# Attention and mixture of experts on one core: the scatters of the routed rows spread between accumulating DMAs, nine DMA tiles in odd halves, w2 moved two slots

## The edit

- Each routed row carries a token number and the number of its first expert as floats, so both scatters write the same data; which of the two results it is, is worked out in `experts`, where GpSimd has two small operations for a tile in place of one. Nothing is rewritten between the two scatters of a chunk.
- The eight scatters of a chunk are issued in the even half behind it, one behind each accumulating DMA, instead of four at the end of the odd half and four in a row in the even one.
- Odd halves have nine DMA tiles for eight (the last has eight, at other places). The steps of the routing lie at other tiles (rank at 26 for 22, for one), and the rows are normalised and the gates computed in the half behind.
- The chunk of x for the residual gets a place of its own (shared with `att` and `dens`), so its load waits for the turned attention output and no longer for scatters.
- GpSimd makes its constants after the fifth DMA tile of the first half, not ahead of the first.
- Behind the attention, seven of the sixteen splits of w1 and w3 stand between the steps of the last chunk, for four. w2 is loaded two slots ahead of its split place for one, so ScalarE may be two slots ahead of VectorE.
- The two results of a token lie next to each other in DRAM, and `combine` reads them in 8 DMAs for 16.

```diff
-        N2 = (2 * E + 1) * HK * C
+        N2 = (2 * E + AHEAD) * HK * C
...
-    AT_STAT, AT_AGGR, AT_ROOT, AT_LOGIT, AT_EXP, AT_FIRST, AT_SECOND, AT_COUNT = 0, 3, 7, 10, 15, 14, 17, 20
-    AT_RANK, AT_ROW, AT_SLOT = 22, 24, 27
-
-    AT_AGAIN = 7
-
-
-    DMA_TILES = (3, 7, 10, 14, 17, 20, 24, 27)
+    AT_STAT, AT_AGGR, AT_ROOT, AT_LOGIT, AT_FIRST, AT_EXP, AT_SECOND, AT_COUNT = 0, 3, 6, 9, 13, 16, 17, 20
+    AT_RANK, AT_SLOT = 26, 28
+
+    AT_ROW, AT_GATE = 0, 3
+
+
+
     PIECES = 2
     PH = HALF // PIECES
-    ND = len(DMA_TILES)
-    VH = NT - ND - 1
     LG = E + C
 
+    def dma_tiles(hf):
+        if hf == LAST:
+            return (3, 6, 9, 12, 15, 18, 21, 24)
+        return (3, 6, 9, 13, 16, 19, 22, 25, 28) if hf % 2 else (3, 7, 10, 14, 17, 20, 24, 27)
...
-        xres_of = [xn_at[:, 0:CK * W].rearrange("p (k w) -> p k w", k=CK)] * (NW - 1) + [Q8[:, 0].rearrange("p j w -> p (j w)").bitcast(F32).rearrange("p (k w) -> p k w", k=CK)]
-        att, dens = of_late(W), of_late(W)
+
+
+        att_dens = of_late(CK * W)
+        att, dens = att_dens[:, 0:W], att_dens[:, W:]
+        xres_of = [att_dens.rearrange("p (k w) -> p k w", k=CK)] * (NW - 1) + [Q8[:, 0].rearrange("p j w -> p (j w)").bitcast(F32).rearrange("p (k w) -> p k w", k=CK)]
...
-                sp.wait_ge(cst, 8)
-                sp.dma_start(heads[:, :, C:XW].bitcast(I32), spares).then_inc(pads, 16)
-                sp.wait_ge(xn_clear, 1)
-                load_x(0)
+                sp.wait_ge(csts, 6)
+                sp.dma_start(heads[:, :, C:XW], spares).then_inc(pads, 16)
                 for n in range(NW):
                     if n:
-                        if n > 1:
-
-                            sp.wait_ge(scat1, 16 * TW * (n - 1))
-                            load_x(n - 1)
+                        sp.wait_ge(att_t, 2 * n)
+                        load_x(n - 1)
...
-                def scatter(n, i):
-
-                    g.wait_ge(again if i else placed, n + 1)
-                    if n == 0:
-                        g.wait_ge(pads, 32)
-                    for t in range(TW):
-                        g.indirect_dma_start(xrows[:, :], bass.IndirectOffsetOnAxis(slot[:, i, t:t + 1], 0), xn[:, t], None).then_inc(scat1 if i else scat0, 16)
-
-                g.wait_ge(laid, NW * 12 * 16)
-                g.memset(x1s[:, 0, 0:C], 0.0).then_inc(cleared, 1)
-                for i in range(3):
-                    g.wait_ge(dumped[i], 16)
-                g.wait_ge(q_first, 16 * 3 * HALF)
-                g.wait_ge(q_in[1], 16 * 3 * HALF)
-                g.iota(revi[:], pattern=[[-1, E]], base=E, channel_multiplier=0).then_inc(cst, 1)
-                g.iota(firsti[:], pattern=[[CAPR, E]], base=P, channel_multiplier=0).then_inc(cst, 1)
-                g.iota(rowi[:], pattern=[[0, 1]], base=0, channel_multiplier=1).then_inc(cst, 1)
-                g.iota(places[:], pattern=[[S, 2], [P, NT]], base=1, channel_multiplier=1).then_inc(cst, 1)
-                g.iota(spares, pattern=[[P, E + 1], [0, XW - C]], base=1 + 2 * S, channel_multiplier=1).then_inc(cst, 1)
-                g.memset(before[:], 0.0).then_inc(cst, 1)
-                g.wait_ge(cst, 6)
-                g.affine_select(out=before[:], in_=before[:], compare_op=ALU.is_ge, fill=1.0, base=0,
-                                pattern=[[-1, P]], channel_multiplier=1).then_inc(cst, 1)
-                g.memset(cm[:, 0, :], 0.0).then_inc(cst, 1)
-                g.memset(xn_at, 0.0).then_inc(xn_clear, 1)
+                def scatter(n, k):
+
+                    if k == 0:
+                        g.wait_ge(placed, n + 1)
+                        g.wait_ge(slotted, n + 1)
+                        if n == 0:
+                            g.wait_ge(pads, 32)
+                    t, i = k % TW, k // TW
+                    g.indirect_dma_start(xrows[:, :], bass.IndirectOffsetOnAxis(slot[:, i, t:t + 1], 0), xn[:, t], None).then_inc(scat, 16)
+
+                def constants():
...
+                    for i in range(3):
+                        g.wait_ge(dumped[i], 16)
+                    g.wait_ge(q_first, 16 * 3 * HALF)
+                    g.wait_ge(q_in[1], 16 * 3 * HALF)
+                    g.wait_ge(laid, NW * 12 * 16)
+                    g.memset(x1s[:, 0, 0:C], 0.0).then_inc(cleared, 1)
...
-                        if k == 2 and hf >= 4 and hf % 2 == 0:
-                            scatter(hf // 2 - 2, 1)
-                    if routed(hf) is not None:
-                        scatter(routed(hf), 0)
+                        if hf == 0 and k == 4:
+                            constants()
+                        if hf >= 4 and hf % 2 == 0 and k:
+                            scatter(hf // 2 - 2, k - 1)
                     if hf < LAST:
-                        g.wait_ge(v_sum, VH * (hf + 1))
+                        g.wait_ge(v_sum, VH[hf + 1])
                         for a in range(PIECES):
                             part = slice(a * PH, (a + 1) * PH)
-                            g.wait_ge(dma_sum[a], 16 * ND * (hf + 1))
+                            g.wait_ge(dma_sum[a], 16 * ND[hf + 1])
                             g.dma_start(flat(sums[:, hf % 2, part]), flat(dsums[:, part]), accum_op=ALU.add).then_inc(whole, 16)
-                scatter(NW - 2, 1)
+                    if hf >= 4 and hf % 2 == 0:
+                        scatter(hf // 2 - 2, 2 * TW - 1)
                 for a in range(PIECES):
-                    g.wait_ge(dma_sum[a], 16 * HALFS * ND)
+                    g.wait_ge(dma_sum[a], 16 * ND[HALFS])
+                for k in range(2 * TW):
+                    scatter(NW - 2, k)
 
                 g.wait_ge(totalled, HALFS)
-                g.memset(W2X[:, 2::2, HK - 1, :], 0.0).then_inc(padded, 1)
-                scatter(NW - 1, 0)
-                scatter(NW - 1, 1)
-                g.wait_ge(scat0, 16 * NT)
-                g.wait_ge(scat1, 16 * NT)
+                g.memset(W2X[:, 1 + AHEAD::2, HK - 1, :], 0.0).then_inc(padded, 1)
+                for k in range(2 * TW):
+                    scatter(NW - 1, k)
+                g.wait_ge(scat, 16 * 2 * NT)
...
-                    if m:
-                        s.wait_ge(lo2_r, m)
-                    s.activation(W2S[:, m, HI], W2X[:, m + 1], ACT.Copy, scale=wscale[:, 1:2]).then_inc(hi2_r, 1)
+                    if m >= AHEAD:
+                        s.wait_ge(lo2_r, m - AHEAD + 1)
+                    s.activation(W2S[:, m, HI], W2X[:, m + AHEAD], ACT.Copy, scale=wscale[:, 1:2]).then_inc(hi2_r, 1)
...
-                w_hi(0)
-                w_hi(1)
-                w_hi(2)
+                for m in range(4):
+                    w_hi(m)
                 for t in range(TW):
                     x1_copy(NW - 1, t)
+                    if t < TW - 1:
+                        w_hi(4 + t)
                 s.wait_ge(x1_ready, TW * NW)
                 s.dma_start(x1_v[:, (NW - 1) * TW:, :], x1s[:, :, E:E + C]).then_inc(x1_out, 16)
-                w_hi(3)
                 spread_logits(NW - 1)
-                for m in range(4, 2 * E):
+                for m in range(7, 2 * E):
...
+                    if hf and hf % 2 == 0:
+
+                        v.wait_ge(proj_ps, TW * (hf // 2))
                     v.tensor_copy(att, ps[:, bank(hf % 2)]).then_inc(att_copied, 1)
...
                 def rows(n):
                     if n:
-                        v.wait_ge(scat1, 16 * TW * n)
+                        v.wait_ge(scat, 16 * 2 * TW * n)
                     else:
-                        v.wait_ge(pads, 32)
+                        v.wait_ge(xn_clear, 1)
                     for t in range(TW):
                         v.tensor_scalar(xn[:, t, 0:C], x1s[:, t, E:E + C], mv[:, t, 0:1], rs[:, t], ALU.subtract, ALU.mult).then_inc(xn_ready, 1)
+                    chain(v.tensor_copy(xn[:, :, C], places[:, n * TW:(n + 1) * TW]))
+                    v.wait_ge(xn_ready, TW * (n + 1))
+                    v.tensor_copy(xn[:, :, C + 1], top1[:, :, 0]).then_inc(placed, 1)
 
                 def slots(n):
                     v.wait_ge(last_ps, n + 1)
...
                     for i in range(2):
                         chain(v.tensor_tensor(oh[:, i], oh[:, i], ex[:], ALU.mult))
                     chain(v.tensor_reduce(slot_f[:], oh[:], X, ALU.add))
-                    chain(v.tensor_copy(slot[:], slot_f[:]))
+                    if n:
+                        v.wait_ge(scat, 16 * 2 * TW * n)
+                    v.tensor_copy(slot[:], slot_f[:]).then_inc(slotted, 1)
                     chain(v.tensor_tensor(cm[:, 0], cm[:, TW - 1], both[:, TW - 1], ALU.add))
-                    v.wait_ge(xn_ready, TW * (n + 1))
-                    v.tensor_copy(xn[:, :, C:C + 1].bitcast(I32), places[:, 0, n * TW:(n + 1) * TW].rearrange("p (t a) -> p t a", a=1)).then_inc(placed, 1)
-
-                def place_again(n):
-                    v.wait_ge(scat0, 16 * TW * (n + 1))
```

(126 more changed lines are left out.)

12 lines of the change are left out of this document (6 added, 6 removed).

## The program it belongs to

```python
x = x + attention(ln_c(x))            # 8 heads of 32, 4096 x 4096 scores each,
                                      # q and k divided by their norms, a temperature per head
t = x as 4096 tokens of 256
flat = ln_t(t)
probs = softmax(flat @ router_w.T)    # 8 experts
topk_probs, topk_idx = top_k(probs, 2)
topk_probs /= sum(topk_probs) + 1e-9
h = silu(flat @ w1[e].T) * (flat @ w3[e].T)      # 682 hidden
t = t + sum over the two experts of topk_prob * (h @ w2[e].T)
```

## Baseline

| | us |
|---|---|
| time, median of 3 | 1900.86 |
| the three runs | 1900.86, 3517.89, 1896.97 |
| the profiled execution, its time and its span | 1902.04, 1900.3 |
| first and last start of an exponential of the halves (L890) | 187.0, 1266.2 |
| accumulating DMA of 512 KB, issue to landing, median | 5.8 |
| scatter (L662), time on GpSimd and issue to landing, medians | 2.076, 4.5 |
| busy: TensorE, VectorE, ScalarE, GpSimd | 1668.7, 1390.0, 1241.1, 477.5 |

### One profiled run, no edit

How to read it: one execution, slowest core, us unless ns; L and a number is a source line. 1 busy time by engine, 2 the same in 40 slices (tenths; PEclk the granted TensorE clock), 3 DMA queues, 4 the chain that set the end, 5 groups by cost and what they waited for, 6 DMA issues and landing times. The chain is left out here.

```text
span 1900.3 us, 44329 instructions
## 1 busy us (share of the span) xinstructions
PE 1668.7 (88%) x17050; PEld 802.8 (42%) x17051; DVE 1390.0 (73%) x1731; ACT 1241.1 (65%) x1573; POOL 477.5 (25%) x553
## 2 busy tenths in 40 slices
PE   6995799998998999999998999973099999999994
PEld 3542233432332433333333333322067676767661
DVE  3775699899799799799797898886545545554545
ACT  4765799998798899898897998962422222222222
POOL 2110222223324325225234234233011111111110
PEclk8997899999999999999999999985589999999995
DMA  4564888876786786886786878888031111111117
GB/s 147 168 206 97 221 166 158 170 166 145 164 167 150 165 169 142 178 164 158 162 157 155 173 144 175 173 202 309 7 121 40 39 39 45 39 39 41 43 34 268
DMA packets 118441, 261.61 MB, mean 138 GB/s; under 512 B 18062, under 2 KB 63070, under 8 KB 118034
## 3 DMA queue, kind: packets, MB, share of 16 engines
q0 software_dynamic: 51504, 184.69, 45.0%
q1 hardware_dynamic: 66258, 74.28, 12.7%
q10 hardware_dynamic: 528, 0.52, 0.1%
HBM read 71.05 MB, written 31.23 MB: 54 GB/s over the span
## 5 line engine op out<-in xcount | busy, mean ns | idle before, releaser
L890 ACT ACTIVATE r<-ps 128x1024 f32<-128x1024 f32 x732 | 693.5, 1131 | 79.0 <-DMA r<-r 39.4
L1177 DVE TENSOR_TENSOR r<-r 128x2048 f32<-128x2048 f32 x249 | 570.6, 2292 | 80.5 <-ACT r L890 62.9
L736 PE MATMUL ps<-big 98*32 98x512 f16 x8192 | 578.4, 387 | 56.7 <-ACT r L890 24.7
L736 PEld LDWEIGHTS ps<-big 98*32 98x32 f16 x8192 | 193.9, 96 | 552.4 <-issue 255.2
L754 PE MATMUL ps<-r,big 128*32 128x512 f32 x2928 | 384.9, 602 | 0.0
L890 ACT ACTIVATE late<-ps 128x1024 f32<-128x1024 f32 x292 | 285.7, 1133 | 33.2 <-DMA r<-late 20.8
L1345 ACT ACTIVATE r<-ps 128x512 f16<-128x512 f32 (+1 forms) x142 | 61.9, 488 | 342.8 <-PE ps L1297 342.8
L1290 PE MATMUL ps<-big,r 128*128 x1704 | 274.1, 310 | 10.5 <-issue 8.6
L1177 DVE TENSOR_TENSOR r<-r,late 128x2048 f32<-128x2048 f32 x103 | 236.0, 2292 | 31.6 <-ACT late L890 24.0
L693 POOL DMA_DIRECT2D r<-r x164 | 140.5, 865 | 359.4 <-ACT r L890 196.3
L1373 DVE TENSOR_TENSOR r<-ps,r 128x512 f16<-128x512 f32 (+1 forms) x142 | 72.6, 553 | 194.0 <-ACT r L1345 194.0
(11 more groups left out here) (220 smaller groups left out, 1343.2 us busy)
## 6 DMA issues: line engine op xcount, KB each, us to landing
r<-r POOLq DMA_DIRECT2D x218, 512.0 KB, 5.8
r<-late POOLq DMA_DIRECT2D x68, 512.0 KB, 5.7
wst<-in_w POOLq DMA_DIRECT2D x16, 682.0 KB, 6.4
big<-in_w SPq DMA_DIRECT2D x16, 682.0 KB, 14.0
r<-xrows SPq DMA_DIRECT2D x72, 132.0 KB, 2.1
big<-expert_out SPq DMA_DIRECT2D x16, 512.0 KB, 8.9
big<-klx SPq DMA_DIRECT2D x96, 64.0 KB, 2.0
big<-q_dram SPq DMA_DIRECT2D x168, 32.0 KB, 2.0
```

Of the source, the lines that this page charges most:

```text
L736: m = pe.matmul(ps[r * D:(r + 1) * D, score_banks(h) + b], K8[0:KR, f * HALF + j, t * P + r * D:t * P + (r + 1) * D], Q8[0:KR, f, j, :], s ...
L890: s.activation(Pb[i % NP][:, 2 * a:2 * a + 2], ps[:, at:at + 2], ACT.Exp).then_inc(expd, 1)
L1177: v.tensor_tensor(sums[:, hf % 2], sums[:, hf % 2], Pb[i % NP], ALU.add).then_inc(v_sum, 1)
```

## On the chip

The edit saved 4.0% of the run time.

| | before | after |
|---|---|---|
| time, median, us | 1898.91 | 1821.6 (1815.12 to 1826.86) |
| ratio to before, 95% interval | | 0.9595 (0.9551 to 0.9639) |
| span of the profiled execution, us | 1900.3 | 1817.4 |
| busy: TensorE, VectorE, ScalarE, GpSimd, us | 1668.7, 1390.0, 1241.1, 477.5 | 1649.2, 1372.3, 1238.5, 496.9 |

The change took 77 us off the medians and 82.9 us off the two profiled spans. One execution of the kernel before (3517.89 us) was disturbed: the ratio leaves it out, the median of 1898.91 does not, and the other three took 1896.77, 1896.97 and 1900.86 us.

What follows compares the result with a forecast made beforehand. TensorE was taken to set the pace in the halves, losing 51.8 us mostly to ScalarE's waits for accumulating DMAs. Savings of 38 + 7 + 20 + 2 = 67 us gave 1834 us, between 1806 and 1870 us.

Steps and rivals of the forecast that it cites:

- the sum: Whole kernel: 38 us in the halves, 7 at the start, 20 behind the attention, 2 from paired reads; 67 us.
- 38 us of its 51.8 idle us come back: Halves from 401 us on: of TensorE's 51.8 us not busy in 850 us, 38 us were counted back.
- The gain in the halves is that idle time and no more: Halves: the only term counted was 38 us of TensorE's idle time; no change of its busy time was included.
- ScalarE's 51.0 us of waits for accumulating DMAs: Halves: twelve waits, 30.2 + 20.8 us, taken for DMA tiles behind four scatters in a row; spreading removes most.
- The ninth tile's 2.3 us of VectorE in seven halves: Halves: the ninth DMA tile spares VectorE 2.3 us in seven halves, counted inside the 38 us.
- The rank's and x's waits: Halves: waits of 14.8 and 8.0 us shrink by the later rank and freed load, partly overlapping the accumulation waits.
- 7 us at the start from the constants: Start: ScalarE waits 9.1 us for the first accumulation, behind GpSimd's constants; 7 us counted back.
- 20 us behind the attention: Behind the attention: two slots of lead for w2 remove about 15 us; three splits moved into gaps, 5 us.
- 2 us from paired reads in the last stage: Last stage: the paired reads may give 2 us.
- The way to no gain: Halves: accumulations three tiles apart, with scatters behind, fall behind; waits return, only 29 us outside remains, less some, for 1880 us.

Runs made afterwards that it cites:

- the four kernels: The kernel before (1898.91 us); the changed kernel (1821.6 us); that with eight DMA tiles per half (1836.62 us); the kernel before with only the new tiles (1882.62 us).

## Review

### Why the prediction was right, and which step of it failed

The kernel went from about 1899 to 1822 us. The main cause is that the accumulating DMAs, on which ScalarE's exponentials wait for a free buffer, go out in time again: those waits fell from 60.2 to 12.1 us, and the halves gave 59 of the 83 us between the two traces. The largest single part is the order of GpSimd's DMAs: with the scatters put back in two groups of four and all else changed, the kernel took 1843.6 us, 22 us more. Two further parts are nearly as large: the ninth DMA tile in odd halves (1836.6 us without it) and the two-slot lead of w2 (1836.1 us with one slot).

- **The forecast of 1834 us, faster by over 2%**, held in direction, and the time of 1821.6 us lies inside its range; the sum was 67 us and the measured gain 77. In the sum the halves were too small, and the start and the last stage too large.
- **TensorE sets the pace in the halves, and 38 us of its 51.8 idle us come back.** Right, closely: in the thirteen halves from the first routed one on, its idle time fell from 51.8 to 12.1 us, by 39.7.
- **The gain in the halves is that idle time and no more.** This is the step that failed, by being left out: the sum put the change of TensorE's busy time at nothing. The thirteen halves became 54.9 us shorter, because TensorE's busy time for the same work fell too, from 830.3 to 815.0 us, by 15.2. In the odd halves it is plainest: 800 instructions took 61.4 us at a mean granted clock of 0.97 of 2.4 GHz (in part at the lower level, 1.2 GHz) and 59.7 us at 1.00. Busy time times the mean clock of each half gives 814.3 and 812.4 us, so by this estimate the clock accounts for all but 2 of the 15.2 us. The Trainium skill, Perfetto Trace Analysis, Identifying the Most-Contended Engine, says that matmul busy time is no good measure of how near to its limit TensorE is, since matmuls are pipelined. The busy time misled here for another reason, the clock, by 1.6 us in such a half.
- **ScalarE's 51.0 us of waits for accumulating DMAs come from the scatters and mostly go away.** They went away, down to 9.0 us; the cause was half right. Six of the twelve waits, 27.2 us, stood behind the four scatters in mid-half; grouping the scatters again brought back six waits of 31.0 us at that place. The other six, 23.9 us, stood early in the even halves. There the first DMA tile waits for the fold of the half before, the addition of what the DMAs summed to what VectorE summed; the four scatters in front of it made it at most about 0.5 us later, since it also needs VectorE's last addition of the odd half, which had only just ended. With the scatters spread but eight DMA tiles in the odd half they stood at 20.8 us; with nine tiles in the kernel before, at 25.0; with the whole change they sum to 8.1.
- **The ninth tile's 2.3 us of VectorE in seven halves lie inside the 38 us.** Right as to the place, and too little was made of it: no term of the sum rests on it, yet without the ninth tile the changed kernel took 15 us more, and the new tiles alone took 16 us off the kernel before. Inside an odd half VectorE's additions did not hold TensorE back: with eight tiles in the changed kernel the six odd halves took 358.1 us, for 358.8 with nine. VectorE's lateness showed at two other places: at the rank's input, and at the fold, for which ScalarE paid in the even half behind.
- **The rank's and x's waits shrink.** Right: 14.8 us fell out of the list and 8.0 became 4.0. The rank's wait was 2.1 us in each odd half, 12.7 us of the 18.9 that the six gave; the rest of them goes with the clock.
- **7 us at the start from the constants.** The first half gave 7.2 us, the two behind it lost 3.1. The ten operations themselves had taken 2.6 us; GpSimd had stood still for 19.5 us before them, in waits that the program had ahead of them and that now stand behind the fifth DMA tile. No run took this part back. The loss is nearly gone (0.5 us) in the changed kernel with eight tiles, and does not show in the kernel before with nine, so it takes both; why, is open.
- **20 us behind the attention.** Right: 21.0 us. The lead for w2 was put at 15 us, and with one slot again the stretch was 15.7 us longer and the kernel 14.5; the three splits of w1 and w3 moved into gaps were put at 5 us, and 5.3 us are left for them and whatever else moved in that stretch.
- **2 us from paired reads in the last stage.** Wrong, and small: that stage took 55.9 and 56.0 us. The first `combine` operation waited 14.6 us for its data before and 14.7 after: one DMA of 1024 KB that lands in 13.3 us took the place of two of 512 KB in 8.9.
- **The way to no gain, a chain of sums that falls behind with three tiles between accumulations,** did not come about: nine tiles in odd halves left ScalarE's waits at 9.0 us between 380 and 1190 us. GpSimd did wait longer for the DMA before each accumulation (251.2 us over those 810 us, for 179.7 over 850 us before), so the chain now has less room.

Both kinds of DMA stand in GpSimd's row of the trace, 0.85 us for a piece of an accumulation and 1.0 to 3.1 us for a scatter in the halves, and that is why their order matters. The Trainium skill, DMA: Bandwidth & Descriptors, SWDGE vs HWDGE vs iDMA, ties accumulation during a DMA to those issued from GpSimd; no run here tried another issuer.

### What to carry to other kernels

Where one engine issues both the DMAs that free buffers and DMAs that nobody waits for, put the second kind singly behind the first; four in a row held the issuer for 10 us, and the wait showed on another engine, ScalarE, four microseconds later. But look at what the DMA behind them still waits for: four scatters in a row in front of the fold made it at most 0.5 us later, as the addition that it needs from VectorE had only just ended.

Cut the trace at a marker of the engine that sets the pace. Cut at VectorE's own copies, the odd halves of the four kernels (66.6, 63.5, 65.6 and 64.1 us) are VectorE's busy time plus 2.7 to 3.0 us each, as if VectorE set them; but such a marker moves with VectorE's backlog, and the same odd halves cut at ScalarE's exponentials take 63.5 us in the kernel before and 59.7 us in each of the other three. What tells the two apart is the count of instructions in the stretch: 876 of TensorE in the 65.6 us and 848 in the 63.5, so it had not been held back.

Two engines that take turns on one buffer need two slots of lead between them: the sixteen splits lost 15.9 us for want of one.

### What the runs showed that had not been expected

A scatter of 128 rows holds GpSimd for very different times: 0.97 us for twelve of the sixteen behind the attention in the kernel after (the others 1.5 to 2.4), and 1.0 to 3.1 us in the halves; its mean fell from 1993 to 1613 ns with the scatters apart. Which neighbour makes it long was not tested.

TensorE's busy time fell by 19.5 us for the same work (17050 matmuls in both). In the twelve halves that route or scatter, cut at ScalarE's first exponentials, the mean granted clock before was under full speed (2.4 GHz) in nine, at 0.97 or 0.98, and after in two, at 0.98. All nine had idle time of TensorE in them, 2.1 us in an odd half and 4.6 to 8.4 in an even one; but the other three had as much (2.1, 2.2 and 5.5 us) and full clock, so idle time alone does not tell when it falls. The estimate above puts about 13 us on the clock; no run held it fixed.
